# The edge-placing loop with 7 semaphore increments a step in place of 16, and VectorE's slot arithmetic spread over three turns

## The edit

The semaphores of placing are merged, so that one instruction of each group of instructions on an engine tells for all of them: TensorE has three left (`s_found`, `m_hid`, `m_out`), ScalarE two (`m_in`, `m_act`), VectorE two (`s_looked`, `s_idx`). In all a step has 7 increments where it had 16. The order on the engines changes with it: TensorE now counts step i+1 just before it looks up the bases of step i+1, both after VectorE's lookup of step i; ScalarE makes the source marks in two parts, one before the edge network's activation and one after the assembling of records; a second buffer for the near-source tile and a second PSUM bank for the network's output are used. VectorE's slot chain is spread: turn i does the lookup and the sum of step i, the first slot operations of step i-1 and the last of step i-2, and the six drains of a turn are replaced by two waits for VectorE's own increments. Ranks are made in two runs of four streams.

```diff
--- before.py
+++ after.py
...
@@ -451,10 +451,38 @@
 
             attr = edge_attr_40.rearrange("(p s i) r -> p s (i r)", s=NS, i=SC)
 
+            ITER = SC
+
+            def told_in(first, turns):
+
+                at = {}
+                for group in first + turns:
+                    if group:
+                        n = 1 + max(at.values(), default=0)
+                        at.update((what, n) for what in group)
+                return at
+
+            def early(*steps):
+                return [[(stage, h - back) for stage, back in steps if 0 <= h - back < READY] for h in range(READY + 2)]
+
+            def later(i, *steps):
+                return [(stage, i + ahead) for stage, ahead, lo, hi in steps if lo <= i + ahead < hi]
+
+            hidden_at = told_in(early(("flip", 0), ("hide", 1)), [later(i, ("flip", LEAD + 1, READY, ITER), ("hide", LEAD, READY, ITER)) for i in range(ITER)])
+            multiplied_at = told_in(early(("multiply", 2)), [later(i, ("multiply", LEAD - 1, READY, ITER)) for i in range(ITER)])
+            activated_at = told_in(early(("activate", 1), ("assemble", 2)),
+                                [later(i, ("near", 2, 2, ITER), ("activate", LEAD - 1, READY, ITER), ("assemble", LEAD - 2, READY, ITER)) for i in range(ITER)])
+            taken_at = told_in(early(("take", 0)), [later(i, ("mark", 1, 2, ITER), ("take", LEAD, READY, ITER)) for i in range(ITER + 1)])
+
+            def told(ins, semaphore, at, what):
+
+                if [w for w in at if at[w] == at[what]][-1] == what:
+                    ins.then_inc(semaphore, 1)
+
             def load_edges(b):
                 if b >= 2:
-                    e.wait_ge(m_flip, JB * (b - 1))
-                    e.wait_ge(s_asm, JB * (b - 1))
+                    e.wait_ge(m_hid, hidden_at["flip", JB * (b - 1) - 1])
+                    e.wait_ge(m_act, activated_at["assemble", JB * (b - 1) - 1])
                 e.dma_start(attr_in[:, b % 2, :, :, :].rearrange("p s i r -> p s (i r)"),
                             attr[:, :, b * JB * RBF:(b + 1) * JB * RBF]).then_inc(s_edges[b % 2], 16)
 
...
@@ -758,48 +785,54 @@
                         scattered(2 * pair - 8)
                         scattered(2 * pair - 7)
 
+                out_ps = bank(7 if h % 2 else 2)[0:EP, 0:8 * H]
+
                 def flip():
                     e.wait_ge(s_edges[batch % 2], 16 * (batch // 2 + 1))
-                    e.wait_ge(m_in, h)
+                    if h:
+                        e.wait_ge(m_in, taken_at["take", h - 1])
                     for n in range(4):
                         last = e.transpose(bank(5)[0:2 * RBF, n * EP:(n + 1) * EP], attr_of(s0 + n).rearrange("p j r -> p (j r)"), ident[0:EP, 0:EP])
-                    last.then_inc(m_flip, 1)
+                    told(last, m_hid, hidden_at, ("flip", h))
 
                 def take():
-                    e.wait_ge(m_flip, h + 1)
+                    e.wait_ge(m_hid, hidden_at["flip", h])
                     if h >= 2:
-                        e.wait_ge(m_hid, h - 1)
-                    e.copy(attr_t[0:2 * RBF, h % 2, :], bank(5)[0:2 * RBF, 0:4 * EP]).then_inc(m_in, 1)
+                        e.wait_ge(m_hid, hidden_at["hide", h - 2])
+                    told(e.copy(attr_t[0:2 * RBF, h % 2, :], bank(5)[0:2 * RBF, 0:4 * EP]), m_in, taken_at, ("take", h))
 
                 def hide():
-                    e.wait_ge(m_in, h + 1)
-                    e.wait_ge(m_act, h)
-                    e.matmul(bank(6)[:, 0:4 * EP], F1[:, :], attr_t[:, h % 2, :], start=True, stop=True).then_inc(m_hid, 1)
+                    e.wait_ge(m_in, taken_at["take", h])
+                    if h:
+                        e.wait_ge(m_act, activated_at["activate", h - 1])
+                    told(e.matmul(bank(6)[:, 0:4 * EP], F1[:, :], attr_t[:, h % 2, :], start=True, stop=True), m_hid, hidden_at, ("hide", h))
 
                 def activate():
-                    e.wait_ge(m_hid, h + 1)
+                    e.wait_ge(m_hid, hidden_at["hide", h])
                     if h >= 2:
-                        e.wait_ge(m_out, h - 1)
-                    e.activation(act_t[0:64 + H, h % 2, :], bank(6)[0:64 + H, 0:4 * EP], ACT.Silu, bias=F1B[0:64 + H, 0:1]).then_inc(m_act, 1)
+                        e.wait_ge(m_out, multiplied_at["multiply", h - 2])
+                    told(e.activation(act_t[0:64 + H, h % 2, :], bank(6)[0:64 + H, 0:4 * EP], ACT.Silu, bias=F1B[0:64 + H, 0:1]), m_act, activated_at, ("activate", h))
 
                 def multiply():
-                    e.wait_ge(m_act, h + 1)
-                    e.wait_ge(s_gated, h)
+                    e.wait_ge(m_act, activated_at["activate", h])
+                    if 2 <= h < READY:
+                        e.wait_ge(s_gated, h - 1)
                     for n in range(4):
-                        last = e.matmul(bank(7)[0:EP, n * 2 * H:(n + 1) * 2 * H], act_t[:, h % 2, n * EP:(n + 1) * EP], F2[:, :], start=True, stop=True)
-                    last.then_inc(m_out, 1)
+                        last = e.matmul(out_ps[:, n * 2 * H:(n + 1) * 2 * H], act_t[:, h % 2, n * EP:(n + 1) * EP], F2[:, :], start=True, stop=True)
+                    told(last, m_out, multiplied_at, ("multiply", h))
 
                 def cut_off():
-                    e.wait_ge(m_out, h + 1)
+                    e.wait_ge(m_out, multiplied_at["multiply", h])
                     out_free()
-                    e.tensor_tensor(out_of(F_GATE, F_GATE + H), bank(7)[0:EP, 0:8 * H].rearrange("p (s j w) -> p s j w", s=4, j=2),
-                                    fields_s[:, streams, 2 * pair:2 * pair + 2, 2:3].broadcast_to([EP, 4, 2, H]), ALU.mult).then_inc(s_gated, 1)
+                    last = e.tensor_tensor(out_of(F_GATE, F_GATE + H), out_ps.rearrange("p (s j w) -> p s j w", s=4, j=2),
+                                           fields_s[:, streams, 2 * pair:2 * pair + 2, 2:3].broadcast_to([EP, 4, 2, H]), ALU.mult)
+                    if h < READY:
+                        last.then_inc(s_gated, 1)
 
                 def assemble():
-                    e.wait_ge(m_flip, h + 1)
                     out_free()
                     e.copy(out_of(0, RBF), attr_in[:, batch % 2, streams, j0:j0 + 2, :])
-                    e.copy(out_of(F_SRC, RW), fields_s[:, streams, 2 * pair:2 * pair + 2, :]).then_inc(s_asm, 1)
+                    told(e.copy(out_of(F_SRC, RW), fields_s[:, streams, 2 * pair:2 * pair + 2, :]), m_act, activated_at, ("assemble", h))
 
                 return dict(flip=flip, take=take, hide=hide, activate=activate, multiply=multiply, cut_off=cut_off, assemble=assemble)
 
...
@@ -837,12 +870,14 @@
 
                 def load_keys(c):
                     if c >= 2:
-                        e.wait_ge(s_rank, KC * (c - 1))
+                        e.wait_ge(s_looked, KC * (c - 1))
                     e.dma_start(key_rows[:, c % 2, :], KEYS[c * KC:(c + 1) * KC, :].rearrange("i e -> (i e)").partition_broadcast(EP)).then_inc(s_keys[c % 2], 16)
 
                 def load_sources(i):
-                    if i >= 2:
+                    if i in (2, 3):
                         e.wait_ge(s_bst, 2 * (i - 2) + 1)
+                    if i >= 4:
+                        e.wait_ge(m_act, activated_at["near", i - 2])
                     e.dma_start(source_rows[:, i % 2, :], SOURCES[:, i, :].unsqueeze(1).broadcast_to([2, 64, 4 * EP])).then_inc(s_srcrows[i % 2], 16)
 
                 if name == "scalar":
@@ -866,18 +901,18 @@
 
                 if name == "tensor":
                     def count(i):
-                        e.wait_ge(s_hot, i + 1)
-                        if i:
-                            e.wait_ge(s_based, i)
+                        if i == 0:
+                            e.wait_ge(s_hot, 1)
+                        else:
+                            e.wait_ge(s_looked, i)
                         for q in range(4):
-                            last = e.matmul(hist_ps[:, q, :, :].rearrange("p s b -> p (s b)"), pair_of(one_bs, i, q), pair_of(one_bd, i, q), start=True, stop=True)
-                        last.then_inc(s_flat, 1)
+                            e.matmul(hist_ps[:, q, :, :].rearrange("p s b -> p (s b)"), pair_of(one_bs, i, q), pair_of(one_bd, i, q), start=True, stop=True)
 
                     def find_bases(i):
-                        e.wait_ge(s_bst, 2 * i + 2)
-                        if i:
-                            e.wait_ge(s_looked, i)
-                            e.wait_ge(s_based, i)
+                        if i < 2:
+                            e.wait_ge(s_bst, 2 * i + 2)
+                        else:
+                            e.wait_ge(m_in, taken_at["mark", i])
                         for q in range(4):
                             o = (q // 2) * 512 + (q % 2) * 4 * NB
```

(147 more changed lines are left out.)

## The program it belongs to

```python
gate = silu(edge_attr @ F1W + F1b) @ F2W + F2b
gate = gate + (emb[z[src]] * (emb[z[dst]] @ adapt)).sum(-1, keepdims=True)
cw = where(distances < CUT, 0.5 * (cos(pi * distances / CUT) + 1.0), 0.0)
agg = segment_sum(gate * h[dst] * (cw * mult[dst])[:, None], src, N)
...
for i in range(4):                      # attention over the same edges
    score = (Q[src] * K[dst]).sum(-1) + 0.1 * (edge_attr * Q[src][:, :40]).sum(-1) + logm[dst]
    alpha = segment_softmax(score, src)
    h = ln(h + leaky(concat([h, segment_sum(alpha[:, None] * (h[dst] @ Wm[i]), src, N)]) @ Wu[i]))
```

## The kernel as it stood

| what | value |
|---|---|
| time before, median of 3 runs | 8853.88 us |
| the profiled execution's own time | 8906.6 us |
| its span in the profile | 8904.8 us |
| first to last indirect DMA issue of placing | 376.6 to 2821.6 us |
| busy over the whole span: PE / DVE / ACT / POOL | 6899.8 / 6005.0 / 4762.9 / 5507.6 us |
| mean granted TensorE clock | 0.883 of full speed |
| in 1600 to 1800 us, a stretch of placing: PE / DVE / ACT / POOL busy | 99.96 / 120.98 / 48.72 / 131.86 us |

### Its profile

The page is one execution under the profiler, slowest core; times in us unless marked ns, Lnnn a source line. Parts: engine busy times, 40 slices in busy tenths (PEclk is TensorE's granted clock), DMA queues, the critical chain, the costliest instruction groups (busy, mean ns, idle before and its releaser), DMA issues. The chain is left out here.

```text
span 8904.8 us, 295514 instructions
## 1 busy us (share of the span) xinstructions
PE 6899.8 (77%) x143255; PEld 6076.8 (68%) x89873; DVE 6005.0 (67%) x15778; ACT 4762.9 (53%) x15185; POOL 5507.6 (62%) x7877
## 2 busy tenths in 40 slices
PE   4444444444444999998699979998999889997998
PEld 4433333333334888888588858886888778877998
DVE  5555556555555999998788868886888678773111
ACT  0122222222223888887488858886888778881000
POOL 2266666666665666666488858885888678880000
PEclk9876777666766999999799979998999899998999
DMA  9522222222223777777377737773777457654565
GB/s 392 200 73 73 73 79 76 76 74 79 74 74 100 255 252 248 252 251 235 122 236 234 237 101 233 235 233 100 241 236 239 139 194 232 227 191 197 236 254 209
DMA packets 729824, 1616.57 MB, mean 182 GB/s; under 512 B 91576, under 2 KB 421272, under 8 KB 723955
## 3 DMA queue, kind: packets, MB, share of 16 engines
q1 hardware_dynamic: 668858, 1514.12, 50.1%
q0 software_dynamic: 52768, 77.90, 2.8%
q10 hardware_dynamic: 6809, 5.50, 0.2%
HBM read 1177.09 MB, written 420.09 MB: 179 GB/s over the span
## 5 line engine op out<-in xcount | busy, mean ns | idle before, releaser
L2014 ACT ACTIVATE vals<-carry_h,weight 128x49 f32<-128x49 f32 x9604 | 2326.3, 330 | 6.5
L1010 POOL DMA_INDIRECT edge_records<-rec_space,slot_all x1600 | 1579.5, 987 | 1128.9 <-DVE slot_all L993 659.9
L437 PE MATMUL psum<-TT,hd_t 128*128 128x97 bf16 x9604 | 1379.5, 208 | 108.7 <-POOL ts L2130 69.2
L431 PE MATMUL psum<-TT,hd_t 128*128 128x97 bf16 x19208 | 1443.6, 208 | 0.9 <-issue 0.9
L437 PEld LDWEIGHTS psum<-TT,hd_t 128*128 128x128 fp8e4 x9604 | 938.3, 98 | 409.1 <-DVE carry_h L2128 70.0
L2059 POOL TENSOR_TENSOR vals<-vals 128x343 f32<-128x343 f32 x1372 | 1076.7, 785 | 92.8
L2054 POOL TENSOR_TENSOR vals<-vals 128x343 f32<-128x343 f32 x1372 | 1044.0, 761 | 4.7 <-ACT vals L2014 4.7
L772 ACT COPY attr_t<-psum 80x500 f32<-80x500 f32 x200 | 114.4, 572 | 1609.4 <-remote 1197.2
L431 PE MATMUL psum<-ts,hs_t 128*128 128x49 bf16 x19208 | 921.6, 184 | 0.1
L1919 DVE SCALAR_TENSOR_TENSOR xks<-recs,psum 128x343 f32<-128x343 f32 x1372 | 696.3, 508 | 333.4 <-PE psum L431 325.3
L1891 PE MATMUL psum<-vals,hs 128*128 128x147 bf16 x9604 | 873.2, 234 | 24.9 <-POOL vals L2059 24.8
(11 more groups left out here) (360 smaller groups left out, 16412.2 us busy)
## 6 DMA issues: line engine op xcount, KB each, us to landing
AJ<-adjacency SPq DMA_DIRECT2D x35, 5488.0 KB, 16.7
recs<-attributes SPq DMA_DIRECT2D x196, 686.0 KB, 5.4
hs<-one_hots SPq DMA_DIRECT2D x392, 336.0 KB, 3.1
one_hots<-hots SPq DMA_DIRECT2D x343, 336.0 KB, 4.2
edge_records<-zeros SPq DMA_DIRECT2D x49, 2278.5 KB
recs_g<-edge_records SPq DMA_DIRECT2D x343, 325.5 KB, 5.1
recs<-attributes SPq DMA_DIRECT2D x196, 514.5 KB, 3.7
hd_t<-one_hots SPq DMA_DIRECT2D x196, 448.0 KB, 4.5
```

What stands on the lines that cost most here:

```text
L431: return e.add_instruction(mybir.InstMatmult(name=nc.get_next_instruction_name(), engine=mybir.EngineType.PE, ldweights=False, start_tenso ...
L437: e.matmul(out, hot, parts[0], start=True, stop=False)
L1010: e.indirect_dma_start(REC[:, :], bass.IndirectOffsetOnAxis(ap=slot_all[:, i % SR, s:s + 1], axis=0), rec_rings[:, (i // 2) % 4, s, i % 2, ...
L2014: last = e.activation(vals[:, c, 0, :], carry_h[:, par(back), c, :], ACT.Copy, scale=weight[:, par(back), c:c + 1])
```

## Forecast, written ahead of the run

VectorE's turn was taken to set placing's pace: about 8.0 us quiet plus 2.8 stalls, put at 10.9 us a step against 12.2, saves 260 us. Less 30 for the tighter lead, 8854 - 230 = 8624 us, range 8490 to 8800.

## Measured

Run time went up by 2.4%.

The changed kernel takes 9066.9 us (median of 8 runs, 9038.1 to 9087.5) against 8853.6 us for the kernel before in the same runs (8836.7 to 8866.5). The ratio is 1.0241, with a 95% interval of 1.0226 to 1.0256. I had forecast 8624 us, so both the size and the direction were wrong.

The account below looks back on a forecast made before the run.

Parts of the forecast that it names:

- GpSimd's eight issues make 10.2 us a step, and it waits for VectorE's slots: Placing: eight issues of 0.97 us, about 0.30 between them, make 10.2 us; GpSimd waits 30.0 us in 200 for slots.
- A quiet turn of VectorE falls from 8.8 to about 8.0 us: VectorE's turn in placing: removing the drains' plain cost, estimated at 0.8 us a turn, brings 8.8 to about 8.0 us.
- The stalls fall from some 3.4 to about 2.8 us a turn, since two or three places of a hold are left where there were five: Idle times before VectorE's small slot operations following a drain: fewer such places, so average stalls fall from 3.4 to 2.8 us.
- the long turn: The larger of two sizes of VectorE's turn before the change: 15.8 us, from 1605.83 to 1621.67, holding idle times.
- VectorE's turn sets the pace, so 10.9 us a step in place of 12.2: Placing: VectorE, not GpSimd, paces the 200 steps; 10.9 us a step instead of 12.2 saves 260 us.
- 30 us off for the tighter lead of VectorE over the scatters: Slots are told two turns later against the same record ring; 30 us is taken off the 260 us saving.
- The way to slower that I named, a longer round trip between TensorE and VectorE in every turn, for 8994 us: TensorE's count follows VectorE's lookup, lengthening each turn's round trip; 0.7 us a step gives 8994 us; chance of slower 0.07.

## Afterwards

### Why the prediction was wrong

The main cause, shown: in this kernel the increments that TensorE makes reach the other engines late while GpSimd issues scatters without a break, up to 21.6 us after the matmul's end in the profile, and most of the late ones (174 of 235) land when it has stopped. So the stage runs in cycles, and its cost is GpSimd's pause in each, the time from its stopping to VectorE's next telling of slots. The change put 6.0 us (median) of VectorE's turn between the place where VectorE is held and that telling, where there had been some 2.5 us (1.2 to 3.3, as one counts). In the profiled executions the pauses summed to 559.5 us in place of 409.1, and the stage grew by 151.0. With the telling moved right behind the place of the hold, and nothing else, the kernel took 8859.1 us, 208 us less than the changed one, and equal to before within 0.2%.

Point by point:

- *GpSimd's eight issues make 10.2 us a step, and it waits for VectorE's slots*: right. The issues stayed at 0.97 us with 0.30 between them.
- *A quiet turn of VectorE falls from 8.8 to about 8.0 us*: the fall was right, the level wasn't. The turn of 8.8 us held an idle time of 0.8 us and was taken for a quiet one. Turns without an idle time of over 1 us took 7.8 us before and 6.9 us after (medians). With half of the scatters left out, where GpSimd pauses in every step, the changed kernel was the faster one (8067.4 against 8199.7 us). The turns were 7.76 and 6.68 us there. The saving is real work, and in the whole kernel it is lost because it doesn't lie on the path of the cycle.
- *The stalls fall from some 3.4 to about 2.8 us a turn, since two or three places of a hold are left where there were five*: this step failed. Against quiet turns of 7.8 and 6.9 us the stalls were 4.4 us a step before (of 12.2) and 6.1 us after (of 13.0), so they rose where a fall was forecast. I took them for a cost of each drain or small operation. They did go from those places, and the wait came back in one piece at the moving-on of the bases: VectorE's idle times of over 1 us in the stage sum to 1141.1 us after, 838.9 us before. In the changed kernel a stall is not a sum over places. It is the time until GpSimd stops, wherever VectorE happens to stand: 960.3 of the 1141.1 us ended in a pause of GpSimd. For the kernel before my picture was half right, since there 447.8 of the 838.9 us ended while GpSimd was still issuing. Its trace had the hint all the same: the long turn ended at 1621.67, right after a stop of GpSimd at 1618.88, and I read the two engines' rows apart.
- *VectorE's turn sets the pace, so 10.9 us a step in place of 12.2*: failed with it. (Its terms, 8.0 and 2.8, add up to 10.8; the slip is worth 20 us of time and changes nothing.) Being quick between two holds makes runs of scatters longer (45 runs of three steps, 3 before), and a longer run is a longer hold. After a run of three steps the pause was 9.16 us on average, so by an estimate (30.6 + 9.2) / 3 = 13.3 us a step, against (20.4 + 3.7) / 2 = 12.0 for the runs of two steps before.
- *30 us off for the tighter lead of VectorE over the scatters*: not seen in that form. The record ring held VectorE only in a kernel in which GpSimd was made to wait for the scatters of the step before (9226.7 us). The first scatter did come 18.8 us later, for the greater part by the two turns of telling late.
- *The way to slower that I named, a longer round trip between TensorE and VectorE in every turn, for 8994 us*: the sign was right and the reason wasn't. With the chain put back into one turn, and TensorE's new order and the 7 increments kept, the kernel took 8840.8 us, ratio to before 0.9964 (0.9945 to 0.9983). The new order costs only together with the spread chain: with the chain spread but TensorE's old order and the 16 increments, the kernel took 8921.7 us (ratio 1.0083).

What the two halves of the change do is thus settled in size: fewer increments and the new order with the old chain -0.4%, the spread chain with the old increments +0.8%, both +2.4%. They don't add. I read this so, that the first decides where VectorE is held, and the second what lies between there and the telling; that moving the telling alone takes the whole loss away (8859.1 us) bears this out for the changed kernel. It is not the whole of what the spread chain costs. With the old increments, VectorE's own telling reached GpSimd late in 41 of 96 pauses (107.4 of 440.7 us), up to 8.3 us after the end of its instruction; in the changed kernel this was so in 10 of 79 (21.2 of 559.5 us), in the kernel before in none.

Open: what holds the increments back, GpSimd's issuing or the landing of its scatters (leaving out half of the scatters halved both), and why some land in the middle of a run. Matmuls behind the late ones started on time, and in the changed kernel's stop at 1639.84 us three increments landed in order within 0.2 us of each other. But a matmul's end in the profile is modelled, so a late increment can't be told from a late end of its write. The Trainium skill, "Perfetto Trace Analysis", section "Tensor Engine Instruction (MATMUL, LD_WEIGHTS)", says the same of the end, and that TensorE's update is pushed only after PSUM has acknowledged the last bytes and must then propagate; by that, both stretches lie behind the end that we see, and this trace can't split them. A modelled end is no reason for VectorE's late increments: in one stop of the kernel with the chain alone spread, the increment came 6.2 us after VectorE's instruction had ended, and GpSimd went on 0.3 us behind it. Why they are late with the spread chain only is open too.

### What to carry to other kernels

Where one engine issues scatters back to back and the others fall silent until it stops, read the rows of both engines side by side: as far as the stalls of one end right after the other's stop, their number and place are not a cost that can be taken off one by one. Then count the cycle: the run, the release, and the work from where the waiting engine is held to the thing that restarts the other; put that thing right behind the hold. A shorter turn is worth nothing there if it moves the hold further from the restart.

### What the runs showed of the hardware that I had not expected

- TensorE's increments were up to 21.6 us late while GpSimd issued indirect DMAs of 0.97 us with 0.30 us between them; with four issues in a step and a pause behind them (1.9 us at the median in the changed kernel), none was over 1 us late, and with eight issues and a wait for the scatters of the step before, none over 5.9 us.
- VectorE's own increments can be late too. With the slot chain spread and no drains, 50 of 162 recorded tellings of slots were over 1 us late, up to 8.0 us, and GpSimd stood still for them; in the kernel before, whose chain has drains, none of 107 was.
- The Trainium skill, "VectorE: DVE Perf Modes", section "The TRN2 errata — SBUF-src ops pay a fixed extra latency per instruction", warns that a high rate of increments from one engine can deadlock another, and that dense increments on completion from several engines should be spaced. No run here stood still for good. What the traces show beside it is a delay that a lower number of increments didn't cure (235 of 508 of TensorE's over 5 us late with 7 a step, 394 of 792 with 16), and that pauses of the scattering engine did.
- Moving one operation of 0.16 us some 2.1 us later in VectorE's turn (behind the moving-on, which ends at 1617.43 where the telling stood at 1615.36) made the kernel 208 us faster.
- The last of a step's eight scatters landed 4.0 us after GpSimd's last issue had ended (1634.92 to 1638.93) and 4.4 us (1619.89 to 1624.27) in the kernel that waits for them.
